# Last stage of a graph-network kernel: unrolled, accumulator read in place by TensorE, x added by GpSimd, eight PSUM banks

**Profiler page.** The page is one execution under the profiler, slowest core; times in us unless marked ns, Lnnn a source line. Parts: engine busy times, 40 slices in busy tenths (PEclk is TensorE's granted clock), DMA queues, the critical chain, the costliest instruction groups (busy, mean ns, idle before and its releaser), DMA issues. The chain is left out here.

```text
span 2341.7 us, 64776 instructions
## 1 busy us (share of the span) xinstructions
PE 2256.2 (96%) x21698; PEld 1931.5 (82%) x21698; DVE 1835.2 (78%) x4040; ACT 1523.2 (65%) x4292; POOL 1584.6 (68%) x1611
## 2 busy tenths in 40 slices
PE   5979999999999999999999999999999999999976
PEld 4758888888888888888888888888888888888853
DVE  5757888788778878887887788788878887887768
ACT  3856666666666666666666666666666666666667
POOL 0257777777777777777777777777777777777601
PEclk9979999999999999999999999999999999999975
DMA  4533333333333333333333333333333333333326
GB/s 119 167 89 93 89 88 91 90 88 87 90 85 87 87 89 87 85 87 89 85 87 89 87 86 86 90 86 85 87 89 86 87 88 87 85 87 90 80 75 201
DMA packets 145209, 217.27 MB, mean 93 GB/s; under 512 B 32512, under 2 KB 116160, under 8 KB 145168
## 3 DMA queue, kind: packets, MB, share of 16 engines
q0 software_dynamic: 79408, 144.20, 22.8%
q1 hardware_dynamic: 65472, 71.78, 11.3%
q10 hardware_dynamic: 288, 0.85, 0.1%
HBM read 200.65 MB, written 16.06 MB: 93 GB/s over the span
## 5 line engine op out<-in xcount | busy, mean ns | idle before, releaser
L579 POOL DMA_INDIRECT gathered<-h_table,src_sb x1563 | 1551.2, 992 | 534.8 <-issue 411.6
L653 ACT ACTIVATE weighted_onehot<-onehot,edge_stream 128x64 f32<-128x64 f32 x2088 | 527.3, 335 | 281.0 <-DVE onehot L680 281.0
L720 DVE TENSOR_TENSOR messages<-weights_ps,gathered 128x384 f32<-128x384 f32 (+2 forms) x1305 | 575.2, 507 | 0.0
L822 PE MATMUL sums_ps_b<-messages,weighted_onehot 128*64 128x160 f32 (+1 forms) x6264 | 549.9, 308 | 0.0
L822 PE MATMUL sums_ps_a<-messages,weighted_onehot 128*64 128x160 f32 (+1 forms) x6264 | 524.0, 310 | 0.0
L822 PEld LDWEIGHTS sums_ps_b<-messages,weighted_onehot 128*64 128x64 f32 x6264 | 476.0, 136 | 17.6
L738 DVE TENSOR_TENSOR acc<-acc,out_ps 96x128 f32 x524 | 147.1, 281 | 403.5 <-PE out_ps L860 403.1
L822 PEld LDWEIGHTS sums_ps_a<-messages,weighted_onehot 128*64 128x64 f32 x6264 | 433.0, 137 | 29.9 <-issue 0.2
L803 PE MATMUL weights_ps<-fc,hidden_parts 128*128 128x224 f32 x3132 | 414.7, 282 | 3.4 <-DVE messages L720 3.4
L803 PEld LDWEIGHTS weights_ps<-fc,hidden_parts 128*128 128x128 f32 x3132 | 372.9, 193 | 4.2 <-issue 4.2
L840 PEld LDWEIGHTS turned_ps<-ident,sums 128*128 128x128 f32 x1566 | 161.9, 141 | 237.5 <-ACT sums L633 165.0
(11 more groups left out here) (96 smaller groups left out, 1428.9 us busy)
## 6 DMA issues: line engine op xcount, KB each, us to landing
edge_stream<-in_edge_stream SPq DMA_DIRECT2D x261, 204.0 KB
gathered<-h_table,src_sb POOLq DMA_INDIRECT x1563
y<-out_rows POOLq DMA_DIRECT2D x14, 560.0 KB, 3.8
xin<-in_x SPq DMA_DIRECT2D x24, 320.0 KB, 3.4
h_table<-rows POOLq DMA_DIRECT2D x24, 320.0 KB, 4.4
x_again<-in_x SPq DMA_DIRECT2D x14, 320.0 KB, 3.0
x_again<-in_x SPq DMA_DIRECT2D x14, 240.0 KB, 2.8
src_sb<-in_src ACTq DMA_DIRECT2D x1, 783.0 KB, 6.6
```

The source lines that it names most:

```text
L579: pool.indirect_dma_start(b["rows"][:, slot, t, :], None, table[:, :], bass.IndirectOffsetOnAxis(ap=of, axis=0)).then_inc(b["rows_in"][slo ...
L653: last = act.activation(b["s"][:, n % 2, t, c, :], b["hot"][:, t, :], ACT.Copy, scale=b["est"][:, n % RING, at:at + 1])
L720: last = dve.tensor_tensor(blocks(m, at, count, NV, NV), w[:, :, of:of + NV].unsqueeze(2).broadcast_to([P, STEP_TILES, count, NV]), blocks ...
L822: last = pe.matmul(out, lhs, rhs, start=start, stop=stop, skip_group_check=True)
```

**Timings so far.**

- time, median of 3: 2344.31 us (2343.77 to 2345.44)
- profiled execution: own time / span: 2343.36 us / 2341.7 us
- last stage: first load of x issued / last store issued: 2257.91 us / 2336.34 us
- busy over the whole span: PE 96%, VectorE 78%, ScalarE 65%, GpSimd 68%
- granted TensorE clock, whole execution / last stage: 0.976 / 0.50
- moved by DMA from 2258 us to the end: 16.14 MB
- stores of y: seven tiles each, median from issue to landing: 3.8 us
- loads of x: four tiles each, median from issue to landing: 3.0 us
- ScalarE table loads in the last stage: 6, mean 1283 ns

**Task.**

```python
h = jnp.maximum(_layernorm(x, axis=-1), 0.0)
# in the layer, with node_features = h and a = node_attr:
sc_s = s @ sc_ws * a ...; sc_v = ...          # self connection
agg_s = segment_sum(mid_s, edge_dst)          # edge messages, 200,000 edges
agg_v = segment_sum(mid_v, edge_dst)
pre_s = sc_s + agg_s @ lin2_ws * a ...        # 96 columns
pre_v = sc_v + einsum(agg_v, lin2_wv) * a ... # 32 x 3 columns
scalars = silu(pre_s[:, :64])
gates = sigmoid(pre_s[:, 64:96])
gated = gates[:, :, None] * pre_v
x = x + concatenate([scalars, gated.reshape(n, 96)], axis=-1)
```

**Modification.** All engines' loops of the last stage are written out. TensorE transposes straight from `acc`, so ScalarE's copy and its buffer go. ScalarE keeps the sigmoid and touches that function once at the start. VectorE keeps the two gating instructions. GpSimd adds x, once for four tiles (128x640). SyncE issues the loads (six batches of four tiles ahead) and the stores (four output buffers of four tiles each; before, two of seven). PSUM is used as eight banks instead of seven.

```diff
-        xin = sb("x_again", [P, TURN, FEAT])
-        part = sb("acc_part", [OUTS, GROUP, 2, P])
-        sig = sb("sigmoid", [P, GROUP, OUTS])
-        out = sb("out_rows", [P, TURN, FEAT])
+        xin = sb("x_again", [P, X_AGAIN, BATCH, FEAT])          # X_AGAIN = 6, BATCH = 4
+        sig = sb("sigmoid", [P, 2 * BATCH, OUTS])
+        warm = sb("sigmoid_table_loaded", [1, 1])
+        out = sb("out_rows", [P, OUT_RING, BATCH, FEAT])        # OUT_RING = 4
+        ps = ctx.enter_context(nc.psum_tensor("pre_ps", [P, PRE_RING, BANK], F32))   # PRE_RING = 8
...
+        @block.sync
+        def _(sp):
+            for b in range(X_AGAIN):
+                load(b)
+            for b in range(BATCHES):
+                u = b % OUT_RING
+                sp.wait_ge(rows_ok, b + 1)
+                sp.dma_start(y_v[:, upto[b]:upto[b + 1], :], out[:, u, 0:size[b], :]).then_inc(out_done[u], 16)
+                if b + X_AGAIN < BATCHES:
+                    load(b + X_AGAIN)
...
+        @block.tensor
+        def _(pe):
+            for t in range(NODE_TILES):
+                if t >= PRE_RING:
+                    pe.wait_ge(gated_ok, t - PRE_RING + 1)
+                for c in range(2):
+                    last = pe.transpose(pre(t, c * OUTS, OUTS), k["acc"][:, c, t * P:(t + 1) * P],
+                                        k["ident"][0:OUTS, 0:OUTS])
+                last.then_inc(pre_ok, 1)
+
+        @block.scalar
+        def _(act):
+            act.activation(warm[:, :], k["ident"][0:1, 0:1], ACT.Sigmoid)
+            for t in range(NODE_TILES):
+                act.wait_ge(pre_ok, t + 1)
+                if t >= 2 * BATCH:
+                    act.wait_ge(gated_ok, t - 2 * BATCH + 1)
+                act.activation(sig[:, t % (2 * BATCH), :], pre(t, OUTS, OUTS), ACT.Sigmoid,
+                               scale=k["a"][:, t:t + 1]).then_inc(sig_ok, 1)
+
+        @block.vector
+        def _(dve):
+            for t in range(NODE_TILES):
+                b, n = divmod(t, BATCH)
+                u = b % OUT_RING
+                if n == 0 and b >= OUT_RING:
+                    dve.wait_ge(out_done[u], 16 * (b // OUT_RING))
+                a, s = k["a"][:, t:t + 1], sig[:, t % (2 * BATCH), :]
+                dve.wait_ge(sig_ok, t + 1)
+                dve.scalar_tensor_tensor(out=out[:, u, n, 0:NS], in0=pre(t, OUTS, NS), scalar=a, in1=s[:, 0:NS],
+                                         op0=ALU.mult, op1=ALU.mult)
+                dve.scalar_tensor_tensor(
+                    out=out[:, u, n, NS:FEAT].rearrange("p (i c) -> p i c", i=3),
+                    in0=pre(t, 0, VEC).rearrange("p (i c) -> p i c", i=3), scalar=a,
+                    in1=s[:, NS:OUTS].unsqueeze(1).broadcast_to([P, 3, NV]),
+                    op0=ALU.mult, op1=ALU.mult).then_inc(gated_ok, 1)
 
         @block.gpsimd
         def _(pool):
...
+            for b in range(BATCHES):
+                u, n = b % OUT_RING, size[b]
+                pool.wait_ge(x_in[b % X_AGAIN], 16 * (b // X_AGAIN + 1))
+                pool.wait_ge(gated_ok, upto[b + 1])
+                pool.tensor_tensor(out[:, u, 0:n, :], out[:, u, 0:n, :], xin[:, b % X_AGAIN, 0:n, :], ALU.add)\
+                    .then_inc(rows_ok, 1)
```

More of the change, by code:

```diff
@@ L21 @@
 NODES_PAD = NODE_TILES * P
[L22 to L26, removed]
 BATCH = 4
@@ L32 @@
 STATS_AHEAD = 3
+X_AGAIN = 6
+OUT_RING = 4
+PRE_RING = 8
 TILES_W = 3
@@ L919, in finish_stage @@
 def finish_stage(nc, k, x, y):
-    TURN = 2 * GROUP
     x_v = x.rearrange("(t p) f -> p t f", p=P)
     y_v = y.rearrange("(t p) f -> p t f", p=P)
+    size = [min(BATCH, NODE_TILES - BATCH * n) for n in range(BATCHES)]
+    upto = [0]
+    for n in size:
+        upto.append(upto[-1] + n)
     with ExitStack() as ctx:
@@ L932, in sem @@
             return ctx.enter_context(nc.semaphore(name))
-        xin = sb("x_again", [P, TURN, FEAT])
-        part = sb("acc_part", [OUTS, GROUP, 2, P])
-        sig = sb("sigmoid", [P, GROUP, OUTS])
-        out = sb("out_rows", [P, TURN, FEAT])
-        ps = [ctx.enter_context(nc.psum_tensor(f"pre_ps{n}", [P, BANK], F32)) for n in range(GROUP)]
-        x_in = [sem(f"x_again_in{c}") for c in range(len(LOADS))]
-        part_ok = sem("part_ready")
+        xin = sb("x_again", [P, X_AGAIN, BATCH, FEAT])
[3 more added lines that the diff above has]
+        ps = ctx.enter_context(nc.psum_tensor("pre_ps", [P, PRE_RING, BANK], F32))
+        x_in = [sem(f"x_again_in{u}") for u in range(X_AGAIN)]
         pre_ok = sem("pre_ready")
@@ L944, in finish_stage, with pre @@
         rows_ok = sem("out_rows_ready")
-        out_done = [sem(f"out_done{g}") for g in range(2)]
-        rows_free = [sem(f"out_rows_free{g}") for g in range(2)]
+        out_done = [sem(f"out_done{u}") for u in range(OUT_RING)]
         block = ctx.enter_context(nc.Block())
-        def load(sp, turn, c):
-            lo, hi = LOADS[c]
-            sp.dma_start(xin[:, lo:hi, :], x_v[:, bass.ds(turn * TURN + lo, hi - lo), :]).then_inc(x_in[c], 16)
+        def pre(t, at, width):
+            return ps[:, t % PRE_RING, at:at + width]
@@ L953, in _, with load @@
         @block.sync
         def _(sp):
[L955 to L960, removed]
+            def load(b):
+                u = b % X_AGAIN
+                sp.dma_start(xin[:, u, 0:size[b], :], x_v[:, upto[b]:upto[b + 1], :]).then_inc(x_in[u], 16)
+            for b in range(X_AGAIN):
+                load(b)
@@ new lines, in _ @@
+            for b in range(BATCHES):
[4 more added lines that the diff above has]
+                    load(b + X_AGAIN)
+            for u in range(OUT_RING):
+                sp.wait_ge(out_done[u], 16 * len(range(u, BATCHES, OUT_RING)))
+        @block.tensor
[7 more added lines that the diff above has]
+                last.then_inc(pre_ok, 1)
@@ L962, in _ @@
         @block.gpsimd
         def _(pool):
[L964 to L1039, removed]
```

**Effect.** Run time went down by 1.3%.

The changed kernel takes 2314.51 us (median of 4, 2312.56 to 2315.40), the kernel before 2344.04 us beside it: a ratio of 0.9872, 95% interval 0.9855 to 0.9889, so 29.5 us less. The profiled execution took 2312.56 us with a span of 2310.4 us.

The account below looks back on a forecast made before the run. The prediction took the DMA engines as the last stage's limit: gates from 2263 us, 98 tiles at 0.54 (53 us) to 2316, about 4 us more to 2320 instead of 2341.7; saving 22 us gives 2322 us, range 2312 to 2332.

Parts of the forecast that it names:

- VectorE's gates, 0.42 us per tile: Last stage: without the addition of x, VectorE keeps only the two gates, 0.42 us per tile instead of 0.65.
- 0.40 us per tile: Last stage: TensorE's work per tile, taken from six transposes in 1.19 us at the half clock.
- The DMA engines become the limit ... 0.50 to 0.54 per tile: Last stage: about 310 GB/s when full, 332 in the best microsecond; 16.1 MB need 49 to 53 us.
- The 2312 us that the prediction gave for the DMA at its best rate: Whole kernel: time if the DMA ran at its best rate, 2312 us instead of 2322.
- The fear that stores in shorter pieces would be slower: Last stage: stores cut into shorter pieces may cost somewhat more; no separate size given.
- The ring of output buffers: Last stage, four buffers: gates 1.7, addition 1.5, store 3.8 to 5, together 7 to 8.2 us for 16 tiles.
- GpSimd's addition, assumed at 1.5 us: Last stage: 128x640 addition assumed at 1.5 us; at 3.4 us, 25 take 85 us, kernel about 2355 us; slower 0.03.
- Begin and tail: Last stage: gates begin near 2263 us instead of 2264.7; half an addition, a two-tile store and the end take about 4.

**Why the prediction had the right direction and the right price for VectorE, and overrated the time per tile.**

The prediction was 2322 us within 2312 to 2332, from the sum of a first gate at 2263 us, 98 tiles at 0.54 us and 4 us behind the last gate. The kernel took 2314.5 us.

**The main cause.** VectorE set the pace of the last stage, at 0.65 us per tile, and the addition of x was 0.23 of that. With the addition put back on VectorE and all else as changed, the kernel took 2330.9 us: 16.4 of the 29.5 us are gone again. With ScalarE's copy put back too it took 2332.2 us. The remaining 10 us to the kernel before come from what these two leave: the written-out program, one table load in place of six, four output buffers of four tiles in place of two of seven, x loaded further ahead, eight PSUM banks in place of seven, and loads and stores on SyncE's queue. The traces place 6.4 us of them in gaps of VectorE's work (98 tiles at 0.65 us are 64 us, and it took 70.5 before) and 3.9 in the tail, where a store of two tiles comes last and not one of seven. Before the change VectorE sat idle for 0.6 to 1.1 us at each of the six changes of turn, 5.2 us in all. The profile puts four of these gaps down to the release of a half of the output buffer (first row) and two to a sigmoid (second row, with the 7.8 us before the first gate in it):

```profile
DVE out_rows L1018 <- POOLq L975: 3.5, 4, 1.1
...
DVE out_rows L1018 <- ACT sigmoid L987: 9.6, 3, 7.8
```

These parts were not run one by one. A gap is put down to the wait that ended last, so what the buffers alone or the table loads alone would give back stays open.

**VectorE's gates, 0.42 us per tile: right.** That is the distance between tiles after the change wherever it doesn't wait, and in the whole stage with eight output buffers (40.9 us for 98). TensorE, for which the prediction had 0.40 us per tile, kept up with this pace at clock 0.50.

**The copy on ScalarE.** The copy counts only once VectorE is faster than ScalarE's 0.53 us. Alone, putting it back costs 8 us (2322.8 us); beside the addition on VectorE it costs about 1 (2332.2 against 2330.9). So neither of the two moves gives its whole gain without the other: the addition moved, but with the copy left, brings 0.53 us per tile; the copy removed, but with the addition left, brings 0.65.

**"The DMA engines become the limit ... 0.50 to 0.54 per tile": the mis-sized term.** The prediction took a share of 1.00 in the profile for full. Ten microseconds in the middle of the stage before had moved 224 GB/s at a share of 0.72, so it took at most 310 GB/s, then went to 0.54 us per tile. The share's top in these windows is 1.14. Two microseconds of the trace before showed already that neither 1.00 nor the 332 GB/s that the prediction called the best microsecond is a top (busy time of PE, PEld, DVE, ACT, POOL; granted clock, DMA share, GB/s):

```profile
2273.00:2274.00 1.00, 0.13 (x1) 0.14 (x2) 1.00 (x5) 0.99 (x5) 0.00 (x0) 0.50 1.11 340
...
2287.00:2288.00 1.00, 0.81 (x5) 0.36 (x4) 1.00 (x6) 0.99 (x5) 0.00 (x0) 0.50 0.99 360
```

Scaled to 1.14, 224 GB/s at 0.72 are 355, and the engines moved 350 to 360 once the load was there. The two rows also show that share and rate do not keep one ratio (340 at 1.11, 360 at 0.99), so the rate itself is the safer figure. At 355 GB/s 16.1 MB need 45 us, 0.46 per tile and not 0.54. VectorE's part was forecast at 53 us and took 45.3; these 7.7 us are about the whole distance between the 2322 us forecast and the 2314.5 us measured. The 2312 us that the prediction gave for the DMA at its best rate does not follow from its own terms: 16.1 MB at 332 GB/s are 49 us in place of 53, which makes about 2318. That the range reached down to 2312, and so took in the measured time, owes something to luck. The fear that stores in shorter pieces would be slower did not show either: the stores' packets went from about 4 KB to about 620 B on average, and the rate went up. The Trainium skill (DMA: Bandwidth & Descriptors, Specifications) puts the HBM limit of a core at about 358 GB/s and wants at least 512 B per transfer for the full rate. The trace shows 358 GB/s over ten microseconds with eight output buffers, close to the first figure, and this with rows of 640 B, which are above the second. No run here has shorter rows, and none shows what sets the top of the rate.

**The ring of output buffers: a fair price, and the term that bound.** An output buffer is free again once the gates of its four tiles (1.7 us), the addition and the store are done, and with four buffers that must fit into the time of 16 tiles. The prediction put it at 7 to 8.2 us, 0.44 to 0.51 per tile. With the measured parts, 1.7 + 1.54 + 3.9 = 7.1 us for 16 tiles are 0.45, and the kernel ran at 0.44 to 0.46. With eight buffers and nothing else changed the tiles came every 0.42 us, and the kernel took 2311.7 us against 2316.6 for the changed kernel beside it. The prediction took the DMA rate for the larger term and named the DMA engines as the limit; the ring bound first, and the two stood within 2 us of each other. The load on the DMA engines is what makes the store take 3.9 us: with 19 of x's 25 loads left out it took 2.5, and VectorE ran at 0.42 with the same four buffers.

**GpSimd's addition, assumed at 1.5 us: right.** It took 1.54 us for 128x640 and did not set the pace, with 0.24 us idle before it in the middle of the stage; its 1.5 us do stand in the ring's sum above. VectorE needs 0.92 for the same four tiles (0.23 each, by the distance between starts), so GpSimd takes 1.7 times as long, and that fits where four tiles come every 1.77 us. The Trainium skill (GPSIMD Engine Reference, Performance versus the Vector engine) gives a ratio of 1.96 for an addition of 2048 elements; the ratio here is a little smaller.

**Begin and tail: right.** It was 5.1 us from the first load to the first gate (forecast 5), and 4.2 us behind the last gate (forecast 4).

**What to carry to other kernels.**

Read the pace of a stage from the distance between starts on its fullest engine, take work off it until the next engine's distance is reached, and price all the next ones (here 0.53 for ScalarE with its copy, 0.46 for the transfers, 0.45 for the ring of output buffers and 0.42 for VectorE's gates) before you decide how much to move: a single move stops at the next of them. When work leaves an engine, the ring of buffers behind it must hold its own time plus the whole time of the adder and of a store that has grown slower under the heavier load. Find the top rate, and the top of the profile's DMA share, from the fullest microseconds before you scale a rate by the share.

**What the runs showed of the hardware.**

- The DMA share of the profile reached 1.14 and not 1.00, at 358 GB/s over ten microseconds with eight output buffers and 360 over two in the changed kernel.
- TensorE's granted clock was 1.00 (2.4 GHz) from 2250 to 2256 us in the changed kernel, though no matmul ran from 2254 us on, and 0.50 (1.2 GHz) when the transposes began at 2259.34 us. The rows below are from the changed kernel, with the granted clock third from the end. The clock was 0.50 until 2262 us with the engine busy all the time, rose to 1.00 for 2264 to 2266 us, and from 2268 us to the end of the stage it was 0.50, with the engine busy for 1.45 to 2.00 us of every two up to 2302 us. Why it rose and fell is not shown. The half clock did not set the pace: with x loaded once TensorE kept 0.42 us per tile at clock 0.50.

```profile
2260.00:2262.00 2.00, 2.00 (x15) 2.00 (x14) 1.12 (x6) 1.99 (x9) 0.00 (x0) 0.50 1.12 325
2262.00:2264.00 2.00, 1.97 (x14) 1.65 (x13) 2.00 (x10) 2.00 (x8) 1.20 (x1) 0.69 0.85 259
...
2266.00:2268.00 2.00, 1.94 (x10) 1.27 (x10) 2.00 (x11) 1.47 (x5) 1.75 (x2) 0.67 0.93 255
2268.00:2270.00 2.00, 1.95 (x10) 1.15 (x8) 1.78 (x10) 1.62 (x6) 1.87 (x2) 0.50 1.12 343
```

- GpSimd's additions beside VectorE's gates did not slow these: the two gating instructions took 276 and 307 ns in the changed kernel, with GpSimd adding for 37.7 us of the stage, and 276 and 305 ns before.
